# Two routers merged into their experts' stages, and unused matmuls on TensorE around the norms

**Trace summary.** How to read it: one execution, slowest core, us unless ns; L and a number is a source line. 1 busy time by engine, 2 the same in 40 slices (tenths; PEclk the granted TensorE clock), 3 DMA queues, 4 the chain that set the end, 5 groups by cost and what they waited for, 6 DMA issues and landing times. The chain is left out here.

```text
span 1276.0 us, 21899 instructions
## 1 busy us (share of the span) xinstructions
PE 1122.8 (88%) x7023; PEld 877.7 (69%) x7043; DVE 816.7 (64%) x1976; ACT 569.0 (45%) x972; POOL 586.5 (46%) x455
## 2 busy tenths in 40 slices
PE   6999999999999597898874899889999857959997
PEld 4677777777776266455553799678898844747987
DVE  5467678678674587499984477677888635831112
ACT  2677777776776043134331344453344312404241
POOL 4477677577673151256664122285556404330110
PEclk9899999999999697599995899899999878958999
DMA  5154113122110000132220011443444000010110
GB/s 126 40 145 101 40 41 75 39 61 55 39 39 1 0 1 1 39 79 68 67 59 18 25 41 41 97 89 102 100 114 118 20 1 1 0 50 17 36 47 17
DMA packets 115838, 65.32 MB, mean 51 GB/s; under 512 B 91356, under 2 KB 110920, under 8 KB 115784
## 3 DMA queue, kind: packets, MB, share of 16 engines
q1 hardware_dynamic: 115784, 64.62, 20.9%
HBM read 63.86 MB, written 0.52 MB: 50 GB/s over the span
## 5 line engine op out<-in xcount | busy, mean ns | idle before, releaser
L533 POOL TENSOR_TENSOR l_probs_low<-l_probs,l_probs_high 128x512 fp32r<-128x512 f32 x96 | 127.6, 1329 | 133.0 <-ACT l_probs L492 132.9
L2253 DVE SCALAR_TENSOR_TENSOR X<-ps,e_gate,X 128x128 f32<-128x128 f32 x328 | 88.5, 343 | 127.2 <-PE ps L2206 126.2
L491 ACT ACTIVATE l_probs_high<-ps 128x512 fp32r<-128x512 f32 (+1 forms) x208 | 124.7, 600 | 85.2 <-PE ps L386 83.9
L603 DVE TENSOR_REDUCE l_mx<-ps 128x1 fp32r<-128x1602 f32 x64 | 116.8, 1825 | 66.1 <-PE ps L363 66.1
L631 DVE TENSOR_TENSOR l_probs_low<-l_probs,l_probs_high 128x512 fp32r<-128x512 f32 (+1 forms) x112 | 118.4, 1062 | 27.5 <-ACT l_probs L492 27.2
L2236 ACT ACTIVATE e_hid<-ps,e_b 128x1024 f32<-128x1024 f32 x68 | 75.9, 1116 | 122.1 <-PE ps L2196 122.1
L2206 PEld LDWEIGHTS ps<-e_w,e_hid 128*128 128x128 f32 x1088 | 125.5, 192 | 3.7 <-ACT e_hid L2236 1.9
L2206 PE MATMUL ps<-e_w,e_hid 128*128 128x128 f32 x1088 | 127.0, 276 | 0.0
L492 ACT ACTIVATE l_probs<-ps 128x512 f32<-128x512 f32 (+1 forms) x208 | 123.9, 596 | 0.0
L1594 POOL TENSOR_TENSOR l_krec<-l_n,nhalf 128x26 f32<-128x26 f32 x16 | 71.6, 4477 | 65.2 <-DVE l_n L1888 65.1
L2047 POOL CAST e_w_high<-e_w 128x128 fp32r<-128x128 f32 (+1 forms) x41 | 14.8, 360 | 168.1 <-DMA e_b<-in_b 151.7
(11 more groups left out here) (350 smaller groups left out, 2517.7 us busy)
## 6 DMA issues: line engine op xcount, KB each, us to landing
l_ctxT<-in_ctxT SPq DMA_DIRECT2D x32, 600.4 KB, 4.7
ctx_nat<-in_ctx SPq DMA_DIRECT2D x16, 576.0 KB
wide_context<-in_ctx SPq DMA_DIRECT2D x16, 576.0 KB
l_ctx<-in_ctx SPq DMA_DIRECT2D x16, 576.0 KB
e_w<-in_w SPq DMA_DIRECT2D x18, 256.0 KB, 3.0
e_w<-in_w SPq DMA_DIRECT2D x64, 64.0 KB, 1.8
X<-in_x SPq DMA_DIRECT2D x1, 512.0 KB, 3.9
wqC<-in_wqC SPq DMA_DIRECT2D x1, 512.0 KB
```

The lines of the kernel that those rows point to most:

```text
L491: nc.scalar.activation(ph[0:r, s, :], score, ACT.Exp).then_inc(probs_high, 1)
L533: return nc.gpsimd.tensor_tensor(out, x, high, ALU.subtract)
L603: nc.vector.tensor_reduce(mx[:, b, r:r + 1], ps[:, MAXB:MAXB + 4, :].rearrange("p c n -> p (c n)")[:, 0:CTX + 1], axis=AX.X, op=ALU.max).t ...
L2253: nc.vector.scalar_tensor_tensor(out=m.X[:, tile, :], in0=ps[:, 4 + 2 * (i % 2) + tile // 4, (tile % 4) * P:(tile % 4 + 1) * P], scalar=ga ...
```

**Old kernel.**

- median of 3 runs: 1275.62 us (1269.66 to 1278.42)
- the profiled execution: 1277.77 us, span 1276.0 us
- PE busy: 1122.8 us, 88% of the span
- DVE busy: 816.7 us, 64%
- POOL busy: 586.5 us, 46%
- ACT busy: 569.0 us, 45%
- mean granted clock of TensorE: 0.916

**Task.**

```python
an = _rmsnorm(attn_out, gamma2)
shared = gelu(an @ sh_w1 + sh_b1) @ sh_w2 + sh_b2
logits = an @ router_w + router_b
aff = softmax(logits, axis=-1)
topv, topi = top_k(aff, 3)
gates = sum(one_hot(topi, 31) * topv[..., None], axis=-2)
h = gelu(einsum('bsd,edh->besh', an, re_w1) + re_b1[None, :, None, :])
routed = einsum('bse,besh,ehd->bsd', gates, h, re_w2) + einsum('bse,ed->bsd', gates, re_b2)
return shared + routed + an + attn_out
```

**Change tried.** The router's block and the experts' block become one; the high part of the rows is made by ScalarE and the low part by VectorE instead of GpSimd. The first round of experts is written out, with the turning of the gates after the first expert's down products; the bias products and their addition to X come after the last expert. The logits move from bank 0 to bank 4, the turned gates to banks 6 and 7. In each norm stage (five) TensorE does an unused bf16 product of 512 columns after each of 16 VectorE steps, six before the turns and six after them; ten follow the last projection of each of the two small-heads projections.

```diff
+def keep_busy(nc, m, bank, n):
+
+    for _ in range(n):
+        nc.tensor.matmul(m.ps[:, bank, :], m.ident_bf[:], m.causal_bf[:], start=True, stop=True)
...
 def norm_stage(
...
             def _(pe):
                 if angles is not None:
                     angles.turn_bias(pe)
+                for k in range(2 * PAIRS):
+                    pe.wait_ge(own.sem, first_step + k + 1)
+                    keep_busy(nc, m, 3, 1)
+                keep_busy(nc, m, 3, 6)
                 for t in range(PAIRS):
                     nat_ready.wait(pe, t + 1)
...
                         ins.then_inc(turned.sem, 1)
+                keep_busy(nc, m, 3, 6)
...
 def project_small_heads_stage(
...
                 ins.then_inc(made.sem, 1)
+                keep_busy(nc, m, 2 if rope else 4, 10)
...
+def experts_stage(nc, m, name, n_experts, E, top, wr, br, b2, soft, extra, func, fl):
...
+            def _(pe):
                 for t in range(PAIRS):
+                    ins = nc.tensor.matmul(ps[:, 4, 32 * t:32 * t + E], m.xT[:, t * P:(t + 1) * P], wr[:],
+                                           start=True, stop=True)
                 ins.then_inc(made.sem, 1)
+                pe.sem_inc(down_made.sem, 2)
+
+                xh_ready.wait(pe, 1)
+                xl_ready.wait(pe, 1)
...
+                def turn_gates():
+                    gates_ready.wait(pe, 1)
+                    for t in range(PAIRS):
+                        ins = nc.tensor.transpose(ps[0:E + 1, 6 + t // 4, (t % 4) * P:(t % 4 + 1) * P],
+                                                  m.gates[:, t, 0:E + 1], m.ident[:])
+                    ins.then_inc(turned.sem, 1)
+
+                up(0, 0)
+                up(1, 1)
+                less_ready.wait(pe, 1)
+                down(0, 0)
+                turn_gates()
+                up(2, 2)
+                gT_ready.wait(pe, 1)
+                down(1, 1)
+                for i in range(3, unroll):
+                    up(i, i)
+                    down(i - 1, i - 1)
+                down(unroll - 1, unroll - 1)
+                with pe.Fori(1, turns) as t:
...
+                h_ready.wait(pe, 2 + chunks * n_experts)
                 for t in range(PAIRS):
+                    ins = nc.tensor.matmul(ps[:, t // 4, (t % 4) * P:(t % 4 + 1) * P], gT[:, t * P:(t + 1) * P],
                                            b2[:], start=True, stop=True)
                 ins.then_inc(b_made.sem, 1)
...
+            def _(act):
...
+                nc.scalar.copy(xh[:], m.xT[:]).then_inc(xh_ready.sem, 1)
+                act.sem_inc(h_ready.sem, 2)
                 less_ready.wait(act, 1)
                 nc.scalar.activation(probs, work, ACT.Exp, scale=1.0 if soft else -1.0).then_inc(exps_ready.sem, 1)
+                for i in range(2):
+                    hidden(i, i)
                 turned.wait(act, 1)
+                nc.scalar.copy(gT[:], ps[0:E + 1, 6:8, :].rearrange("p b n -> p (b n)")).then_inc(gT_ready.sem, 1)
...
             def _(dve):
...
+                xh_ready.wait(dve, 1)
+                V.tensor_tensor(xl[:], m.xT[:], xh[:], ALU.subtract).then_inc(xl_ready.sem, 1)
...
                 gated.wait(dve, 2 + PAIRS + PAIRS * n_experts)
+                b_made.wait(dve, 1)
+                chain.link(V.tensor_tensor(m.X[:], m.X[:], ps[:, 0:2, :].rearrange("p b (t d) -> p (b t) d", d=D),
+                                           ALU.add))
```

More of the change, by code:

```diff
@@ L83, in norm_stage @@
         ve, rstd = sb("ve", [P, PAIRS]), sb("rstd", [P, PAIRS])
+        first_step = own.base
         with nc.Block() as block:
@@ L2027, in __init__ @@
         self.loaded = [m.tally(f"expert_weights_loaded_{i}") for i in range(unroll)]
-        self.rows_split, self.weights_split = m.tally("expert_rows_split"), m.tally("expert_weights_split")
+        self.weights_split = m.tally("expert_weights_split")
     def load(self, sp, i, e):
@@ L2034, in load @@
         sp.dma_start(self.B1[:, i, :], b1[ee].rearrange("o p c -> (o p) c")).then_inc(loaded, 16)
[L2036 to L2040, removed]
     def split(self, pool, i, t):
@@ L2050, in split @@
                                 ).then_inc(self.weights_split.sem, 1)
-def router_stage(nc, m, name, E, top, wr, br, b2, soft, extra, first_layers):
+def experts_stage(nc, m, name, n_experts, E, top, wr, br, b2, soft, extra, func, fl):
     ps = m.ps
+    unroll, chunks = fl.unroll, fl.chunks
+    loaded, weights_split = fl.loaded, fl.weights_split
+    up_made, h_ready, down_made, gated, gate_staged = (m.tally("expert_" + n) for n in (
+        "up_made", "hidden_ready", "down_made", "gated", "gate_staged"))
     made, exps_ready, own, less_ready, gates_ready, turned, gT_ready, b_made = (m.tally("router_" + n) for n in (
@@ L2059, in router_stage @@
         "bias_made"))
+    xh_ready, xl_ready = m.tally("expert_rows_high"), m.tally("expert_rows_low")
+    turns = n_experts // unroll
+    assert turns * unroll == n_experts and unroll >= 3
+    even = unroll % 2 == 0
     SPARE = 8 - top
@@ L2062, in router_stage @@
         sb = m.scoped(ctx, name)
+        W2, B1, w1h, w1l, xh, xl = fl.W2, fl.B1, fl.w1h, fl.w1l, fl.xh, fl.xl
+        hid = sb("hid", [P, 2, chunks, ROWS])
+        gate = sb("gate", [P, 2, PAIRS])
         a, w_ = sb("a", [P, PAIRS, E + SPARE]), sb("work", [P, PAIRS, E + SPARE])
         best = sb("best", [P, PAIRS, 8])
-        one = sb("one", [P, PAIRS])
-        tot = sb("tot", [P, PAIRS])
+        one, tot = sb("one", [P, PAIRS]), sb("tot", [P, PAIRS])
         gT = sb("gT", [E + 1, ROWS])
@@ L2073, in _ @@
             def _(sp):
[L2074 to L2081, removed]
+                for i in range(unroll):
+                    fl.load(sp, i, i)
+                with sp.Fori(1, turns) as t:
+                    for i in range(unroll):
+                        down_made.wait(sp, 2 + (t - 1) * unroll + i + 1)
+                        fl.load(sp, i, t * unroll + i)
             @block.tensor
@@ L2085, in _ @@
                 for t in range(PAIRS):
-                    out = ps[:, 0, 32 * t:32 * t + E]
-                    ins = nc.tensor.matmul(out, m.xT[:, t * P:(t + 1) * P], wr[:], start=True, stop=True)
+                    ins = nc.tensor.matmul(ps[:, 4, 32 * t:32 * t + E], m.xT[:, t * P:(t + 1) * P], wr[:],
+                                           start=True, stop=True)
                 ins.then_inc(made.sem, 1)
-                gates_ready.wait(pe, 1)
-                for t in range(PAIRS):
-                    ins = nc.tensor.transpose(ps[0:E + 1, 2 + t // 4, (t % 4) * P:(t % 4 + 1) * P],
-                                              m.gates[:, t, 0:E + 1], m.ident[:])
@@ L2093, in _, with up @@
[L2093 to L2096, removed]
+                pe.sem_inc(down_made.sem, 2)
+                xh_ready.wait(pe, 1)
+                xl_ready.wait(pe, 1)
+                def up(i, e):
+                    weights_split.wait(pe, 2 * e + 2)
+                    for c in range(chunks):
+                        h_ready.wait(pe, 2 + chunks * e + c - 1)
+                        for half in range(2):
+                            out = ps[:, 2 * (((i * chunks) + c) % 2) + half, :]
+                            w, x = slice(c * P, (c + 1) * P), slice(half * BANK, (half + 1) * BANK)
+                            nc.tensor.matmul(out, w1h[:, i, w], xh[:, x], start=True, stop=False)
+                            nc.tensor.matmul(out, w1h[:, i, w], xl[:, x], start=False, stop=False)
+                            ins = nc.tensor.matmul(out, w1l[:, i, w], xh[:, x], start=False, stop=True)
+                        ins.then_inc(up_made.sem, 1)
@@ new lines, in down @@
+                def down(i, e):
+                    gated.wait(pe, 2 + PAIRS + PAIRS * ((e - 1) if (even or i) else e))
+                    for tile in range(PAIRS):
+                        for c in range(chunks):
+                            if tile == 0:
+                                h_ready.wait(pe, 2 + chunks * e + c + 1)
+                            ins = nc.tensor.matmul(ps[:, 4 + 2 * (i % 2) + tile // 4, (tile % 4) * P:(tile % 4 + 1) * P],
+                                                   hid[:, i % 2, c, tile * P:(tile + 1) * P], W2[:, i, c, :],
+                                                   start=(c == 0), stop=(c == chunks - 1))
+                    ins.then_inc(down_made.sem, 1)
@@ new lines, in _ @@
+                up(2, 2)
[6 more added lines that the diff above has]
+                with pe.Fori(1, turns) as t:
+                    up(0, t * unroll)
+                    for i in range(1, unroll):
+                        up(i, t * unroll + i)
+                        down(i - 1, t * unroll + i - 1)
+                    down(unroll - 1, t * unroll + unroll - 1)
@@ L2097, in _ @@
+                h_ready.wait(pe, 2 + chunks * n_experts)
+                for t in range(PAIRS):
```

(115 more changed lines are left out.)

**Forecast.** TensorE was taken as what everything ends on, waiting for a serial tail or running slow, not short of capacity. 1275.6 less 21 for the routers and 6 for the unused matmuls gave 1249 us, range 1238 to 1260.

**After the run.** New time over old: 0.9756, so faster.

The changed kernel takes 1244.7 us (median of 4 runs, 1243.17 to 1245.56), beside 1277.0 for the kernel before in the same session (4 runs, 1269.66 to 1278.95). The ratio is 0.9756, 95% interval 0.9715 to 0.9797: 2.4% faster, 31 us by the ratio and 32 between the medians, inside the predicted range.

A forecast was written before the change was run, and what follows sets the result against it.

The forecast's parts named there:

- the merge starts the experts 14.8 and 11.6 us earlier: Both routers: first expert products no longer wait for gates, bias products or the stage barrier; 26.4 us together.
- 5.5 us come back: Both routers: 1.5 us for turning the gates and 1.3 for the addition to X in each, lost again.
- The net of 21 us for the routers: Both routers: predicted net gain of the merge after what comes back, 21 us.
- the unused matmuls give 6 us net: Norms and projections: unused matmuls raise the clock; net gain 6 us, after real matmuls they hold up.
- two stretches of norm and projection: TensorE busy 15.28 us at clock 0.66 and 9.48 at 0.60; at most 5.2 and 3.8 us would vanish.
- the heads gaining "a little": Heads and the other norms: a little gain from the raised clock, given no size of its own.
- unused matmuls can hold up real ones: Where the clock is still low, unused matmuls delay a real one; counted against the gain within the net 6.
- The strongest case for a slower time: No raised clock, norms and projections delayed 14 us, experts' first round stalls, 21 shrinks to 10: 1280 us; slower 0.02.

**Why the prediction was right in its sum, and wrong in two of its terms.**

The main cause of the gain is that the experts no longer wait for the router's tail. In the kernel before, the first product of an expert stood behind the choice of the gates, their turning, the bias products, their addition and a barrier between two stages, though its weights had been ready for 14.8 and 11.6 us. With the stages merged it starts 0.26 us after its weights. From the logits to the first product the first router takes 4.27 us in place of 19.00, the second 6.84 in place of 19.10. Of these 27.0 us the experts' stages give 7.5 back, and 19.5 stay, by one traced execution of each kernel. With the merge alone, without any unused matmul, the same stretches took 4.14 and 6.02 us, 19.3 stayed by the traces, and the kernel took 1256.3 us against 1270.0 before, 1.1% faster (0.7 to 1.5), or 14.4 us (9 to 19).

Point by point:

- That the merge starts the experts 14.8 and 11.6 us earlier: measured from the logits, 14.7 and 12.3. Right.
- That 5.5 us come back, through the turned gates and the addition behind the last expert: 7.5 came back, 5.5 of it in the first router. This term was too small. It left out that the first down products also waited for a semaphore that VectorE raised only after its whole router work and the addition of Y to X. TensorE stood for 1.81 us, and the granted clock was 0.69 in the 9.52 us between the first expert product and the first gating (VectorE adding a result, times its gate, to X). With this increment moved to the start of VectorE's work, the kernel took 1240.5 us in place of 1244.7 (in another session), and by the traces the first stage gave back 1.9 us in place of 5.5. The two additions were of the size foreseen (1.22 us each), and the turning too once the clock held (1.04). The net of 21 us for the routers was thus 19.5 by the traces and 14.4 by the whole times, whose interval of 9 to 19 leaves 21 out.
- That the unused matmuls give 6 us net, about half of what the clock could win in two stretches of norm and projection, with the heads gaining "a little": this is the step that failed, in its place and its size. By the traces all stages but routers and experts became 13 us shorter; 4.0 of that came in the trace of the merge alone too, without any unused matmul, so 9 to 13 are left for the matmuls. By the whole times they gave 9.5 us (7 to 12), added alone. The two projections gave 5.9, but the norms ahead of them took 3.0 of it back. The large part, 11.4, came from the opening of the wide heads (the first projections of the attention stage ahead of the first router), which the prediction had not read. In the traced execution of the kernel before, that opening ran at a granted clock of 0.55 for 29.29 us, though TensorE was busy for 27.42 of them. With nothing but 28 unused matmuls of 512 columns put into the norm ahead of it, it ran at 1.00 and took 17.90. With the same 28 at 16 columns it ran at 0.69 and took 24.72. With the 28 taken out of the changed kernel it took 24.60, and the kernel 1250.7 us in place of 1244.7, in another session. So 6.7 us of the 11.4 are shown to be the work of these matmuls; the step from 29.3 to 24.7 came without it, with the clock at 0.69 in place of 0.55, and why the clock differed there stays open.
- That unused matmuls can hold up real ones: they did, in three of five norms, by 1.0, 1.95 and 2.1 us. In the second of these the turns began 3.5 us after VectorE had started on their rows, behind the unused matmuls, in place of 0.4 us. The strongest case for a slower time had put 2 us on each of five norms and two projections, and no raised clock. The clock rose, so the case did not come.

So the sum was near since two terms missed in opposite directions: the unused matmuls gave more than foreseen (3.5 us by the whole times, 3 to 7 by the traces), and the routers less (6.6 and 1.5). That the two nearly cancelled was luck.

The Trainium skill, "TensorE: Matmul & The Clock Gate", Part 1: The HAM clock gate, states that the low clock is the default and activity releases it. The pair of 512 and 16 columns agrees: the same instructions with more work left the next stage at 1.00 and not 0.69. The kernel before does not: at 27.42 busy us in 29.29 its mean granted clock there was 0.55. Here the measurement decides: being busy by the profile's records was not enough in that stretch.

What stays open: how much of the gain a user sees depends on the run that one compares with. Three sessions gave medians of 1277.0, 1270.0 and 1274.0 us for the kernel before. Added alone, the merge gave 14.4 us and the unused matmuls 9.5, 23.9 together, against the median of 1270.0; the kernel with both lay 25.3 under that median, and 32.3 under the 1277.0 of its own session. All traces of stages are compared with one execution of the kernel before, of 1277.8 us; no shorter one was traced. What spreads these runs is open. In a session of 22 runs of the kernel before, the mean granted clock rises from about 0.917 to 0.926 as the time falls from the longest to the shortest, so clock and time go together, but in which stage was not shown. The opening of the wide heads does not explain it alone: with the 28 unused matmuls at 16 columns a traced execution took 1277.9 us although its opening took 24.72 and not 29.29.

**What to carry to other kernels.**

When a stage opens with a serial tail of small steps, look for the first heavy product and ask what it really needs; here it needed only rows and weights, and stood 14.8 and 11.6 us behind the weights, which were ready last. Read the granted clock stretch by stage before sizing a change that keeps TensorE busy: the largest gain of the unused matmuls was in a stage that holds none of them, which in the kernel before entered at the low clock and stayed there for some 26 us. And look again, after merging streams, at the increments that a semaphore gets before its loop starts: one that comes after other work is a wait that the profile showed here only as "issue" (1.81 us idle, and 4.2 us of the kernel's time).

**What the runs showed of the hardware that was not expected.**

- TensorE can stay at the low clock while busy. In the kernel before, the stretch from 512.50 to 538.20 had TensorE busy for 24.20 of 25.70 us, at a granted clock of 0.50. Here is that window, and the one behind it (length; busy TensorE, its weight loads, VectorE, ScalarE and GpSimd, with counts; granted clock, DMA share, GB/s):

```profile
512.50:538.20 25.70, 24.20 (x53) 12.07 (x54) 9.48 (x14) 2.29 (x6) 5.24 (x5) 0.50 0.20 48
538.20:560.00 21.80, 20.91 (x202) 11.62 (x206) 19.34 (x64) 8.58 (x15) 11.41 (x10) 0.99 0.23 58
```

- The time of these runs went with their clock. Of 22 runs of the kernel before in one session, the five longest (1276.6 to 1278.1 us) had a mean granted clock of 0.916 to 0.918, the five shortest (1265.7 to 1268.3) 0.925 to 0.927. Four runs of the changed kernel, at 0.951 to 0.955, lay within 2.4 us, the 22 within 12.3; but four runs with the merge alone, at 0.927 to 0.932, lay within 2.5, so a narrow spread in four runs says little. The same section of the Trainium skill says, of a kernel's start, that the number of products that run at the low clock differs from run to run of one kernel; the spread of the mean clock of one kernel, 0.916 to 0.927, agrees.
